# Maxima in the step of their scores, the exponential first on ScalarE, and the last row factors one ffn step later

## The chip, the cores and the metric

The kernel runs on the 8 cores of one Trainium2 chip, each core on its own eighth of the batch, with no traffic between cores. The time is that of the slowest core, in device microseconds, median of several runs. Each core has TensorE (PE; its weight loads are listed as PEld), VectorE (DVE), ScalarE (ACT), GpSimd (POOL) and the queue that issues DMAs (SP). Each engine takes its own instructions strictly in the order written and meets the others only at semaphores.

## The reference

x is 64 graphs of 128 nodes by 512 channels; adj is one 128x128 0/1 mask per graph. Cut to what matters:

```python
h = relu(layernorm(x))                       # no gain, no bias
# layer 0 (nodes to edges), mask adj transposed
edge = LN1(attn(q(h), k(h), v(h), adj.T) + h)
# layer 1 (edges to nodes), mask adj
n2   = LN2(attn(q2(h), ek(edge), ev(edge), adj) + h)
out  = x + LN3(n2 + W2 @ gelu(W1 @ n2 + b1) + b2)
# attn: 8 heads of 64; scores * 1/8, -inf where mask is 0, softmax over the row, times values
```

Everything is float32. The large products run as three products of a high and a low part (hi·hi, hi·lo, lo·hi), so each weight and each activation is first split in two.

## The kernel before

A core has 8 graphs in two groups g of 4 (GB = 4). One list of steps is written out by `attention_steps` and `ffn_steps` (L90, L261). Every engine walks the same list and emits its own part of each step, so the list fixes the order on every engine.

A group has two layers of 8 units. A unit is one graph and the four heads of one parity: v = 0..7 inside the layer, graph b = v // 2, parity v % 2. The run number is 2g + layer, 0 to 3. For unit u these steps exist:

- `scores` (PE, L1058): 16 products for both parities of a graph, so it stands once per two units. It waits until the maxima of the pair before have been taken (s_masked).
- `shift` (DVE, L889 and L893): mask the scores and take the row maxima (four pieces), then subtract them. It writes prob[u % 2] and so waits until `pt` of unit u - 2 has read it.
- `exp` (ACT, L747), `pt` (PE, L1067: four transposes), `pt_evac` (ACT, L736: their copy out of PSUM), `av` (PE, L1080: eight products with the values), `norm` (DVE, L901 and L907), `add_h` (POOL, L632: adds h_row). `finish` stands for pt and pt_evac, `values` for av, norm and add_h.
- `ln_row` (DVE L802/L804, then three small POOL instructions L593 to L597): the row factors of a graph; `apply` (ACT, L753) applies them; `h_again` (ACT, L742) recomputes h in h_row for add_h.
- `turn` (PE, L983) transposes a finished row of edges or nodes, `turned` (ACT L692 four times, DVE L820 and L822) applies gain and bias and splits it in two.

Between these stand half tiles of the dense products, `half` (PE, L1014: six products of 512 columns). They are the filling that keeps PE busy while the other engines do a unit. `L0_HALVES` and `L1_HALVES` say how many stand in each unit. What a step does not use follows in the bridge, the stretch after unit 7 and before unit 8.

In group 1 ScalarE and VectorE also prepare the ffn weights in every unit: `prep_hi` (ACT, L769) makes the high part from x_row[i % 2], `prep_lo` (DVE, L925) the low part, and only then may SP load piece i + 2 into the same x_row (`prep_load`, L556). prep_hi stands after the half tiles of a unit, prep_lo near the head of the next one. `PREP_L1` says how many a unit of layer 1 has; in layer 0 there is one.

The order inside unit u (with v > 0) is: scores if v is even, shift(u), prep_lo, pt and pt_evac of u - 1, apply and h_again if v is even, exp(u), the half tiles, prep_hi, av, norm and add_h of u - 1, turn. In the ffn part, step f has gelu, split (DVE, L932 and L934), down (PE, L1023: twelve products), and one prep_hi, prep_lo and prep_load for the first ten f; down(f) needs split(f), and gelu stands first on ScalarE.

Of the kernel before, what the change touches and what calls it, by code (L numbers as in the profile page):

```python
# [79 lines left out]
TILE_NO = {tile: n for n, tile in enumerate(TILES)}  # L80

SCORE_ORDER = tuple((j, par) for j in range(HU) for par in range(2))
L0_HALVES = (2, 1, 2, 1, 2, 1, 2, 1)
L1_HALVES = (3, 2, 2, 2, 2, 2, 2, 3)
PREP_L1 = (0, 1, 2, 1, 2, 2, 0, 2)
FFN_PREPS = PREPS - 12 - sum(PREP_L1)
# [3 lines left out]
def attention_steps(g):  # L90

    out = []

    def turn(*what):
        out.extend([("turn",) + what, ("turned",) + what])

    first, last = g == 0, g == GROUPS - 1
    halves = []
    prep_no = [0, 0]

    def tiles(kinds, gg=g):
        for kind, m in kinds:
            n = TILE_NO[(kind, gg, m)]
            halves.extend([(n, 0), (n, 1)])

    def half(count):
        for n, part in halves[:count]:
            out.append(("half", n, part))
            if part == 1:
                out.append(("evac", n))  # L110
        del halves[:count]

    def finish(unit):
        out.extend([("pt", unit), ("pt_evac", unit)])

    def values(unit):
        out.extend([("av", unit), ("norm", unit), ("add_h", unit)])

    def prep(count):
        for _ in range(count):  # L120
            out.append(("prep_hi", prep_no[0]))
            prep_no[0] += 1

    def prep_lo():
        while prep_no[1] < prep_no[0]:
            out.extend([("prep_lo", prep_no[1]), ("prep_load", prep_no[1] + 2)])
            prep_no[1] += 1

    for u in range(UNITS):
        layer, v = divmod(u, LAYER_UNITS)  # L130
        unit = g * UNITS + u
        run = 2 * g + layer
        if u == 0:
            tiles(L0_TILES)
        if u == LAYER_UNITS:
            if last:
                tiles([("up", t) for t in range(EARLY_UPS)], 0)
            else:
                tiles(FIRST_TILES, 1)
        if v % 2 == 0:  # L140
            out.append(("scores", unit))
        out.append(("shift", unit))
        if u == 6:
            out.append(("turned", "edge", g, 0))
        prep_lo()
        has_prev = v > 0 or (u == 0 and not first)
        if has_prev:
            finish(unit - 1)
        if v % 2 == 0:
            if v >= 4:  # L150
                out.append(("apply", run, v // 2 - 2))
            elif layer == 0 and not first:
                out.append(("apply", run - 1, v // 2 + 2))
        if v % 2 == 0:
            out.append(("h_again", run, v // 2))
        if first and u in (5, 7):
            out.append(("relu_x", (u - 5) // 2))
        out.append(("exp", unit))
        if v in (3, 5, 7):
            out.append(("ln_row", run, (v - 3) // 2))  # L160
        if u == 1 and not first:
            out.append(("ln_row", run - 1, 3))
        if (last and u == 2) or (first and u == LAYER_UNITS + 2):
            out.append(("mask", run + 1))
        if (first and u == LAYER_UNITS) or (last and u == 0):
            out.append(("load_adj", run + 1))
        if first and u in (2, 4):
            out.append(("ln_x", (u - 2) // 2))
        half(L0_HALVES[v] if layer == 0 else 2 if last else L1_HALVES[v])
        if last:  # L170
            prep(1 if layer == 0 else PREP_L1[v])
        if last and u == 7:
            out.append(("load_early",))
        if has_prev:
            values(unit - 1)
        if u == 0:
            out.append(("load_h", run, 1))
            if first:
                out.extend([("load_x", 0), ("load_x", 1)])
        if v >= 2 and v % 2 == 0:  # L180
            if v // 2 + 1 < GB:
                out.append(("load_h", run, v // 2 + 1))
            elif not (last and layer == 1):
                out.append(("load_h", run + 1, 0))
        if first and layer == 1 and v == 4:
            out.extend([("prep_load", 0), ("prep_load", 1)])
        if first and u == UNITS - 1:
            out.append(("keep_stats",))
        if layer == 0 and v in (5, 7):
            out.append(("turn", "edge", g, v // 2 - 2))  # L190
        if u == LAYER_UNITS - 1:

            tiles(BRIDGE_TILES)
            other = ("h", 1) if first else ("n2", 0)

            def load_x(b):
                if first:
                    out.append(("load_x", b))

            def next_x(step, b):  # L200
                if first:
                    out.append((step, b))

            out.append(("turned", "edge", g, 1))
            half(1)
            finish(unit)
            out.append(("apply", run, 2))
            half(2)
            values(unit)
            out.extend([("load_h", run + 1, 1), ("turn", "edge", g, 2), ("ln_row", run, 3), ("turned", "edge", g, 2)])  # L210
            if first:
                out.extend([("turn",) + other + (0,), ("turn",) + other + (1,)])
            load_x(2)
            load_x(3)
            prep_lo()
            half(2)
            out.append(("apply", run, 3))
            half(1)
            out.append(("turn", "edge", g, 3))
            if last:  # L220
                out.extend([("turn",) + other + (0,), ("turn",) + other + (1,)])
            out.append(("turned", "edge", g, 3))
            if last:
                prep(2)
            half(3)
            out.extend([("turned",) + other + (0,), ("turned",) + other + (1,)])
            prep_lo()
            next_x("ln_x", 2)
            next_x("ln_x", 3)
            half(2)  # L230
            next_x("relu_x", 2)
            next_x("relu_x", 3)
            if last:
                turn(*other, 2)
            half(2)
            if first:
                turn(*other, 2)
            if last:
                turn(*other, 3)
            half(2)  # L240
            if first:
                turn(*other, 3)
            else:
                prep(2)
            half(3)
    if last:
        prep_lo()

        tiles([("up", EARLY_UPS), ("up", EARLY_UPS + 1)], 0)
        for i, (n, part) in enumerate(halves):  # L250
            if i == 1:
                finish(unit)
                out.append(("apply", run, 2))
            elif i == 2:
                values(unit)
            out.append(("half", n, part))
    assert last or not halves
    return out


def ffn_steps():  # L261

    out = []
    for f in range(GROUPS * FT):
        g, t = divmod(f, FT)
# [12 lines left out]
            out.append(("down", f))  # L278
        if f == 0:
            out.append(("ln_row", 3, 3))  # L280
        if f == 1:
            out.append(("apply", 3, 3))
        if f < FFN_PREPS:
            i = f + PREPS - FFN_PREPS
# [24 lines left out]
def program_steps():  # L309
    out = []  # L310
    for g in range(GROUPS):
        out.extend(attention_steps(g))
    preps = [s[1] for s in out if s[0] == "prep_hi"]
    assert preps == list(range(PREPS - FFN_PREPS))
    return out + ffn_steps()
# [864 lines left out]
```

## Time and profile before

| What | Value |
|---|---|
| time, median of 3 runs (range) | 406.09 us (405.07 to 406.11) |
| the profiled execution's own time | 406.05 us |
| its span, slowest core (core 6) | 404.1 us |
| spans of the 8 cores | 402.0 to 404.1 us |
| PE, PEld busy | 390.0, 327.3 us |
| DVE, ACT, POOL busy | 234.1, 175.4, 101.0 us |
| mean granted TensorE clock, all cores | 0.995 to 0.999 |

A span is counted from the first to the last instruction; the time of the execution is 1.95 us longer than the longest span. A busy PE is not PE at its peak: the products are pipelined, each record is longer than the distance to the next one, and so a short stop shows as less idle time than the distance between the starts. Where a stop matters it is therefore read from starts. Times in rows count from the start of the span of the core named. The whole-kernel strips of the page show PE at 9 tenths in all slices but the first two and the last.

### The profile page before, as it was taken

How to read it: one execution, taken by the hardware profiler on the slowest of the kernel's cores; microseconds unless marked ns; L12 is line 12 of the kernel's file. 1: busy time of each engine (PE TensorE's matmuls, PEld its weight loads, DVE VectorE, ACT ScalarE, POOL GpSimd, SP SyncE). 2: the span in 40 equal slices, each digit the busy share in tenths (PEclk: the TensorE clock that was granted, in tenths of full speed). 3: DMA queues.
4: the chain of work that ended last, by engine and by line, in shares of the span. 5: the costliest groups of instructions: out<-in, count | busy, mean ns of one | idle time of the engine just before them, and what ended most of it. 6: DMA issues, size and time to landing. Idle time of an engine off the chain costs nothing. (4 is left out here: it accounts for less than half of the span.)

```text
span 404.1 us, 6060 instructions; the slowest of 8 cores (402.0 to 404.1 us)
## 1 busy us (share of the span) xinstructions
PE 390.0 (97%) x2132; PEld 327.3 (81%) x2132; DVE 234.1 (58%) x624; ACT 175.4 (43%) x312; POOL 101.0 (25%) x151
## 2 busy tenths in 40 slices
PE   8699999999999999999999999999999999999993
PEld 8478888878888888887888888788888888888882
DVE  3726777561455478965457765763892766322266
ACT  3437456735244557766735676532420111111032
POOL 3310033321022222231002322001970128900002
PEclk9999999999999999999999999999999999999997
DMA  8985001130003134261113412326300014000002
GB/s 189 317 247 185 2 27 28 28 105 0 2 26 94 63 106 107 81 188 47 54 52 93 115 57 78 105 78 131 105 0 0 28 52 114 18 0 0 2 0 104
DMA packets 18317, 30.55 MB, mean 76 GB/s; under 512 B 2032, under 2 KB 4080, under 8 KB 18288
## 3 DMA queue, kind: packets, MB, share of 16 engines
q1 hardware_dynamic: 18288, 30.18, 26.2%
q8 instruction: 17, 0.28, 0.3%
q14 instruction: 12, 0.10, 0.1%
HBM read 27.03 MB, written 3.15 MB: 75 GB/s over the span
## 5 line engine op out<-in xcount | busy, mean ns | idle before, releaser
L632 POOL TENSOR_TENSOR row<-row,h_row 128x256 f32<-128x256 f32 x32 | 23.9, 747 | 133.2 <-DVE row L907 133.2
L780 ACT ACTIVATE proj_k<-bank,bias_up 128x512 f32<-128x512 f32 x24 | 16.6, 691 | 79.6 <-PE bank L1014 79.6
L1014 PE MATMUL bank<-hT_hi,w_q_hi 128*128 128x512 f32 x96 | 39.6, 413 | 2.2 <-DVE w_q_lo L828 1.9
L1014 PE MATMUL bank<-hT_hi,w_q_lo 128*128 128x512 f32 x96 | 37.7, 392 | 0.0
L1014 PE MATMUL bank<-hT_lo,w_q_hi 128*128 128x512 f32 x96 | 37.4, 390 | 0.0
L932 DVE CAST act_hi<-proj_k 128x512 fp32r<-128x512 f32 x24 | 14.8, 617 | 36.7 <-PE bank L1023 36.1
L736 ACT ACTIVATE probT<-bank 128x512 f32<-128x512 f32 x32 | 19.1, 597 | 29.9 <-PE bank L1067 29.7
L889 DVE CUSTOM_DVE_ANT_0 prob<-bank,mask 128x128 f32<-128x128 f32 x128 | 29.4, 285 | 4.3 <-PE bank L1058 4.3
L747 ACT ACTIVATE prob<-prob 128x512 f32<-128x512 f32 x32 | 20.0, 626 | 22.9 <-DVE prob L893 22.9
L901 DVE RECIPROCAL recip<-bank 128x4 f32<-128x4 f32 x32 | 5.6, 176 | 34.6 <-PE bank L1080 34.4
L893 DVE TENSOR_TENSOR prob<-prob,peak 128x512 f32<-128x512 f32 x32 | 23.8, 745 | 1.1
L1014 PEld LDWEIGHTS bank<-hT_hi,w_q_hi 128*128 128x128 f32 x96 | 18.1, 188 | 6.5 <-issue 2.3
L934 DVE TENSOR_TENSOR act_lo<-proj_k,act_hi 128x512 fp32r<-128x512 f32 x24 | 22.5, 936 | 0.8
L1014 PEld LDWEIGHTS bank<-hT_hi,w_q_lo 128*128 128x128 f32 x96 | 18.0, 188 | 4.1
L1067 PE MATMUL bank<-ident,prob 128*128 128x128 f32 x128 | 20.1, 280 | 0.9 <-ACT prob L747 0.9
L1014 PEld LDWEIGHTS bank<-hT_lo,w_q_hi 128*128 128x128 f32 x96 | 18.1, 189 | 3.1
L1014 PE MATMUL bank<-hT_hi,w_k_hi 128*128 128x512 f32 x48 | 19.4, 404 | 0.0
L1014 PE MATMUL bank<-hT_hi,w_k_lo 128*128 128x512 f32 x48 | 18.8, 391 | 0.0
L1014 PE MATMUL bank<-hT_lo,w_k_hi 128*128 128x512 f32 x48 | 18.7, 389 | 0.0
L1080 PEld LDWEIGHTS bank<-val_v,probT 128*128 128x128 f32 x128 | 16.7, 191 | 1.3
L1080 PEld LDWEIGHTS bank<-val_ev,probT 128*128 128x128 f32 x128 | 16.7, 191 | 1.3
L1067 PEld LDWEIGHTS bank<-ident,prob 128*128 128x128 f32 x128 | 14.5, 145 | 3.6 <-ACT prob L747 1.2
(196 smaller groups left out, 1033.7 us busy)
## 6 DMA issues: line engine op xcount, KB each, us to landing
x_row<-in_ffn_w SPq DMA_DIRECT2D x32, 256.0 KB, 2.8
h_row<-in_x SPq DMA_DIRECT2D x18, 256.0 KB, 2.9
val_v<-in_x SPq DMA_DIRECT2D x8, 256.0 KB, 3.9
x_row<-in_x SPq DMA_DIRECT2D x6, 256.0 KB, 3.7
proj_q<-in_w_v SPq DMA_DIRECT2D x4, 256.0 KB, 7.4
proj_ek<-in_w_q SPq DMA_DIRECT2D x1, 1024.0 KB, 12.5
val_ev<-in_w_k SPq DMA_DIRECT2D x1, 1024.0 KB, 13.6
proj_q<-in_w_q SPq DMA_DIRECT2D x1, 1024.0 KB, 10.9
```

Source lines behind the costliest of these rows:

```text
L632: nc.gpsimd.tensor_tensor(dst, dst, parity_heads(h_row[b % 2][:, :], par), ALU.add).then_inc(s_add, 1)
L736: nc.scalar.activation(probT[:, :], ps_probT[:, :], ACT.Copy).then_inc(s_pt_evac, 1)
L747: nc.scalar.activation(prob[unit % 2][:, :], prob[unit % 2][:, :], ACT.Exp, scale=SCALE).then_inc(s_exp, 1)
L780: nc.scalar.activation(act_f(f), ps_tile[n % 2][:, :], ACT.Gelu, bias=bias_up[:, t:t + 1]).then_inc(s_gelu, 1)
L889: masked = nc.vector.tensor_tensor_reduce(dst[:, j, :], src[:, j, :], mask[layer][:, v // 2, :], 1.0, LOWEST, ALU.add, ALU.max, peak[:, un ...
L893: nc.vector.tensor_tensor(dst, dst, peak[:, unit % 2, :].unsqueeze(2).broadcast_to([P, HU, P]), ALU.subtract).then_inc(s_shift, 1)
L901: nc.vector.reciprocal(recip[:, par, :], src[:, :, HD]).then_inc(s_recip, 1)
L932: nc.vector.tensor_copy(hi, act_f(f)).then_inc(s_act_hi, 1)
L934: nc.vector.tensor_tensor(lo, act_f(f), hi.bitcast(F32), ALU.subtract).then_inc(s_act, 1)
L1014: last = nc.tensor.matmul(ps_tile[n % 2][:, :], lhsT, rhs, start=(k == 0 and i == 0), stop=(k == KT - 1 and i == 2))
L1067: last = nc.tensor.transpose(ps_probT[:, j * P:(j + 1) * P], prob[unit % 2][:, j * P:(j + 1) * P], ident[:, :])
L1080: last = nc.tensor.matmul(ps_av[par][:, j * HV:(j + 1) * HV], probT[:, j * P:(j + 1) * P], (val_ev if layer else val_v)[:, b, 2 * j + par, ...
```

## The change

In `attention_steps`: `shift` of an even unit v = 2, 4, 6 and the scores of its pair move from the head of that unit into the unit before it (v = 1, 3, 5), just ahead of its half tiles; only v = 0 keeps both at its head. `shift` of an odd unit moves to the head of the even unit before it. `exp(u)` moves in front of apply and of relu_x, right behind pt_evac (at v = 0 it stays behind them). `h_again` moves from v = 2b to v = 2b + 1, behind the exponential. In group 1 unit 6 has one half tile instead of two, and the bridge has two instead of one between apply(run, 3) and the turn of edge row 3; the rest follows by itself. In `ffn_steps` the last apply stands in step 2 instead of 1.

```diff
-L0_HALVES = (2, 1, 2, 1, 2, 1, 2, 1)
+L0_HALVES = ((2, 1, 2, 1, 2, 1, 2, 1), (2, 1, 2, 1, 2, 1, 1, 1))
@@ attention_steps
+        if v == 0:
+            out.append(("scores", unit))
+        if v == 0:
+            out.append(("shift", unit))
         if v % 2 == 0:
-            out.append(("scores", unit))
-        out.append(("shift", unit))
+            out.append(("shift", unit + 1))
         if u == 6:
             out.append(("turned", "edge", g, 0))
         prep_lo()
         has_prev = v > 0 or (u == 0 and not first)
         if has_prev:
             finish(unit - 1)
+        if v:
+            out.append(("exp", unit))
         if v % 2 == 0:
             if v >= 4:
                 out.append(("apply", run, v // 2 - 2))
             elif layer == 0 and not first:
                 out.append(("apply", run - 1, v // 2 + 2))
-        if v % 2 == 0:
+        if v % 2 == 1:
             out.append(("h_again", run, v // 2))
+        if v == 0:
+            out.append(("exp", unit))
         if first and u in (5, 7):
             out.append(("relu_x", (u - 5) // 2))
-        out.append(("exp", unit))
...
-        half(L0_HALVES[v] if layer == 0 else 2 if last else L1_HALVES[v])
+        if v in (1, 3, 5):
+            out.extend([("scores", unit + 1), ("shift", unit + 1)])
+        half(L0_HALVES[g][v] if layer == 0 else 2 if last else L1_HALVES[v])
...
             out.append(("apply", run, 3))
-            half(1)
+            half(2 if last else 1)
             out.append(("turn", "edge", g, 3))
...
-            half(3)
+            half(len(halves))
@@ ffn_steps
-        if f == 1:
+        if f == 2:
             out.append(("apply", 3, 3))
```

## Rows read from the trace of the kernel before

**Rows 1.** The page, part 1: busy time and instructions of TensorE.
```profile
PE 390.0 (97%) x2132; PEld 327.3 (81%) x2132; DVE 234.1 (58%) x624; ACT 175.4 (43%) x312; POOL 101.0 (25%) x151
```
**Rows 2.** Waits of TensorE, core 6: us in total, times, longest.
```profile
PE bank L1067 <- ACT prob L747: 0.9, 2, 0.5
```
**Rows 3.** Timeline, TensorE, core 6, run 3: start, us, engine, line.
```profile
224.76 1.00 PE L1080 MATMUL bank<-val_ev,probT 128*128 128x65 f32 x8
226.25 0.66 PE L1067 MATMUL bank<-ident,prob 128*128 128x128 f32 x4 [0.49 <-ACT prob L747]
```
**Rows 4.** Timeline, ScalarE, core 6, run 3, v = 4.
```profile
223.16 0.63 ACT L769 ACTIVATE w_q_hi<-x_row 128x512 fp32r<-128x512 f32 x1 [2.79 <-DMA x_row<-in_ffn_w]
...
224.17 0.80 ACT L753 ACTIVATE row<-row,ln_row 128x512 f32<-128x512 f32 x1
...
225.58 0.62 ACT L747 ACTIVATE prob<-prob 128x512 f32<-128x512 f32 x1
```
**Rows 5.** Windows, core 3: busy of PE, PEld, DVE, ACT, POOL; clock; DMA.
```profile
220.00:230.00 10.00, 10.00 (x74) 8.68 (x75) 7.55 (x31) 6.63 (x12) 2.56 (x6) 1.00 0.54 108
```
**Rows 6.** Timeline, TensorE, core 6, bridge of group 1.
```profile
177.92 1.00 PE L1080 MATMUL bank<-val_v,probT 128*128 128x65 f32 x8
178.75 0.61 PE L983 MATMUL bank<-ident,row 128*128 128x128 f32 x4
...
183.10 0.39 PE L1014 MATMUL bank<-w_ev_hi,eT_lo 128*128 128x512 f32 x1
184.23 0.66 PE L983 MATMUL bank<-ident,row 128*128 128x128 f32 x4 [0.75 <-ACT row L753]
```
**Rows 7.** Timeline, ScalarE and TensorE, core 6, ffn steps 1 to 2.
```profile
250.52 0.82 ACT L753 ACTIVATE row<-row,ln_row 128x512 f32<-128x512 f32 x1 [3.85 <-POOL ln_row L597]
...
252.50 0.39 PE L1023 MATMUL bank<-w_ek_hi,act_lo 128*128 128x512 f32 x1
253.70 0.50 PE L1023 MATMUL bank<-w_ek_hi,act_hi 128*128 128x512 f32 x1 [0.81 <-DVE act_lo L934]
```
**Rows 8.** Timeline, TensorE, core 6: one pair of units, one block of scores.
```profile
155.72 1.00 PE L1080 MATMUL bank<-val_v,probT 128*128 128x65 f32 x8
156.65 1.16 PE L1058 MATMUL bank<-proj_k,proj_q 64*128 64x128 f32 x16
...
158.47 0.39 PE L1014 MATMUL bank<-hT_lo,w_q_hi 128*128 128x512 f32 x1
...
161.00 1.00 PE L1080 MATMUL bank<-val_v,probT 128*128 128x65 f32 x8
161.84 0.61 PE L1067 MATMUL bank<-ident,prob 128*128 128x128 f32 x4
...
162.51 0.39 PE L1014 MATMUL bank<-w_v_lo,hT_hi 128*128 128x512 f32 x1
...
164.51 0.61 PE L983 MATMUL bank<-ident,row 128*128 128x128 f32 x4
165.04 1.16 PE L1058 MATMUL bank<-proj_k,proj_q 64*128 64x128 f32 x16
...
203.00 1.16 PE L1058 MATMUL bank<-proj_ek,proj_q 64*128 64x128 f32 x16
...
204.43 0.39 PE L1014 MATMUL bank<-hT_lo,w_q_hi 128*128 128x512 f32 x1
```
**Rows 9.** Timeline, ScalarE, core 6, around turned edge rows of group 1.
```profile
166.83 0.60 ACT L736 ACTIVATE probT<-bank 128x512 f32<-128x512 f32 x1
...
179.40 1.50 ACT L692 ACTIVATE proj_ek<-bank,col 128x128 f32<-128x128 f32 x4 [1.64 <-PE bank L983]
```
**Rows 10.** Timeline, VectorE, core 6, run 3, v = 2: first piece, next instruction.
```profile
212.29 0.29 DVE L889 CUSTOM_DVE_ANT_0 prob<-bank,mask 128x128 f32<-128x128 f32 x1 [0.37 <-PE bank L1058]
...
213.86 0.68 DVE L925 TENSOR_TENSOR w_q_lo<-x_row,w_q_hi 128x512 fp32r<-128x512 f32 x1
```
**Rows 11.** Tile x_row, 203 to 247 us: landing time of its loads.
```profile
DMA to landing us min/median/max: 2.6/2.8/3.8
```

## The prediction

> **What bounds the kernel now.** I read the busy times first: TensorE is busy for 390.0 of the 404.1 us of the slowest core, VectorE for 58% and ScalarE for 43% [rows 1]. So nothing that merely shortens or reorders VectorE or ScalarE work can pay, unless it ends a stop of TensorE. The whole question is how many stops TensorE has after its start-up, which of them the change touches, and which new ones it makes. The list of TensorE's waits shows few stops: the transposes `pt` wait for the exponential twice, 0.9 us in all [rows 2]. A record of TensorE is longer than the distance to the next one, so I size each stop by starts.
>
> *Run 3, v = 5.* Eight `av` products take 0.84 us from first start to the start of `pt` when nothing is late (161.00 to 161.84, [rows 8]). At 224.76 it is 1.49 us [rows 3]: a stop of 0.65. The record shows 0.49 of it as idle, 0.16 less. The second such stop, at v = 7, has 0.9 - 0.49 = 0.41 to 0.44 idle, so about 0.6. ScalarE shows why at v = 4: it waited 2.79 us for a load of ffn weights, then did the copy out of PSUM, then apply and h_again, 225.58 - 224.17 = 1.41 us, and only then the exponential [rows 4]. The stop varies with the loads: core 3 has TensorE busy for the whole 10 us in the same stretch [rows 5].
>
> *Bridge of group 1.* The dense products start 0.23 us apart: in [rows 8], `pt` at 161.84 to the edge turn at 164.51 is 2.67, less 0.84 of `av` leaves 1.83, and the five products from 162.51 to there take 1.83 - 0.67 = 1.16. The last product starts at 183.10, the turn of edge row 3 at 184.23 [rows 6]: 1.13 - 0.23 = 0.90 us of stop, ended by apply.
>
> *Ffn step 2.* 252.50 to 253.70 [rows 7]: 1.20 - 0.23 = 0.97 us of stop. Ahead of it ScalarE stood 3.85 us in front of the last apply, because GpSimd's row factors were late, with gelu(2) queued behind.
>
> The sum of these stops is 0.65 + 0.60 + 0.90 + 0.97 = 3.1 us, and that is all that there is to win.
>
> **The change, part by part.**
>
> *Last apply one step later: -0.97.* ScalarE does prep_hi and gelu(2) in the 3.85 us in which it stood. VectorE then has the parts of gelu(2) as soon as down(0) frees their buffer, about 2.7 us (twelve products) ahead of down(2). Apply is wanted only by a turn eight steps later. What is late next is gelu(3), behind apply: apply ends at 251.34 as before, one prep_hi and gelu(3) take 1.2 more, 252.6, the two splits 1.1, 253.8. Down(3) would start at 252.73 + 2.7 = 255.4. The margin is 1.6 us.
>
> *One half tile from unit 6 into the bridge of group 1: -0.90.* From `av` of unit 7 to the turn is a chain through norm, add_h, the row factors and apply: 184.23 - 177.92 = 6.31 us [rows 6]. TensorE's own work over it is 6.31 - 0.90 = 5.41. One half tile more is 6 x 0.23 = 1.38, so 6.79, more than 6.31: the stop goes, with 0.5 to spare.
>
> *Exponential ahead of apply, h_again in odd units, maxima earlier: -1.25.* In run 3 the exponential comes 1.41 us earlier behind the copy, more than the 0.65 and 0.60 that it was late. Its input is ready: the maxima of unit u are now taken in step u - 1. This is worth 0 where the loads come well, as in [rows 5], and up to 1.8 on another core. I take core 6's 1.25, since it is the slowest.
>
> *Scores moved between `pt` and the half tiles: +0.6.* The same 16 products run, only their neighbours differ. Start to start, in [rows 8], a pair before is: av to scores 0.93, scores through pt to the second product 1.82, av to pt 0.84, pt to the second product 0.67, sum 4.26. After: 0.84 + 0.67 for the even unit; 0.84, then pt to scores, which the trace has only as turn to scores (the same transposes) 0.53, then scores to the second product 1.43, for the odd one, sum 4.31. That is 0.05 a pair, for three pairs in each of four runs 12 x 0.05 = 0.6 us. The bounds are 0 (no change of any distance) and 1.3 (0.11, the distance of two transposes or `av` products, for each of the 12).
>
> The Trainium skill, "TensorEngine Tiling (Array Packing)", Key Properties, says that a change of tiling mode drains TensorE. The scores are the only products that use 64 rows. By that rule the number of changes is what counts, two for each block before and after, and the term would be 0 and the time 0.6 us lower. I go by the rows, as the distances differ with the neighbour.
>
> *Cover lost in unit 6 of group 1: +0.45.* Before, the edge turn at the end of unit 5 is followed by scores and two half tiles. Now `pt` of unit 5 follows at once, one half tile, and `av`. But the list puts the ScalarE part of the turned row ahead of the copy of `pt`. ScalarE starts 0.65 after the turn (178.75 to 179.40, [rows 6, 9]), takes 1.50, and the copy 0.60 [rows 9]: `av` may start at +2.75. TensorE is there at about 0.45 (four transposes; 0.53 if scores follow) + 1.83 = 2.28. That is a stop of 0.45 us. Bounds: 0 if ScalarE is faster to the turn, 1.0 if it comes as late as at 166.83, 2.32 after the turn at 164.51 ([rows 8, 9]). The same place in group 0 has two half tiles and no stop.
>
> *Waits added.* In even units VectorE now waits at the head for `pt` of the same step; low parts, evacuations of value tiles and norm queue behind it. `pt` has no scores in front of it any more, so the maxima begin about 0.6 us after the head of the unit instead of 1.2. In odd units they wait for the scores, ready about 1.8 after the head, and ahead of norm, whose `av` ends at 4 or later; they end by 4.2. Norm is wanted by TensorE only two units on. Of the moved steps none issues a DMA. SP's and GpSimd's steps keep their order, and SP's waits on maxima are met earlier.
>
> *Ffn weight loads in run 3.* One set of maxima with its subtraction occupies VectorE for 213.86 - 212.29 = 1.57 us [rows 10]. In odd units it no longer stands ahead of the low parts, so those loads go out 1.6 us earlier; in even units it still does. I followed the loop load, high part, low part, load with 2.8 us to landing [rows 11]. The copy of `pt` then ends 1.5, 1.3 and 0.4 us ahead of `av` at v = 3, 5 and 6. It costs nothing, but v = 6 is thin, because the 1.1 us of scores no longer stand ahead of its `pt`.
>
> *Sum.* -0.97 - 0.90 - 1.25 + 0.6 + 0.45 = -2.07. The profiled execution took 406.05, its span and 1.95 around it, and agrees with the median of 406.09. 406.05 - 2.07 = **404.0 us**.
>
> **Rivals.**
>
> *A. The run 3 stops only change their name.* ScalarE is late because of the load, not because of apply; then the copy of `pt` is late for `av` where the exponential was late for `pt`. For: the wait of 2.79 us [rows 4], and the missing score block in v = 4 and 6. Against: two half tiles stand between `pt` and `av`, 0.67 + 11 x 0.23 = 3.2 us. The gain of 1.25 is gone: 404.0 + 1.25 = 405.2.
>
> *B. The two costs are not there.* ScalarE reaches the turned row early and the distances around the scores stay. 404.0 - 0.6 - 0.45 = 402.9. For it speaks the skill's rule above; against it [rows 8].
>
> *C. Slower.* The weight loop of run 3 becomes the bound. In even units VectorE waits for `pt`, takes 1.57 us of maxima, and only then frees x_row. If loads take the 3.8 us of [rows 11] instead of 2.8, each of the four units with two pieces (v = 2, 4, 5, 7) ends 1.0 later than the one before let it, 4.0 in all; with the margin of 0.4 used up, `av` of v = 6 and the first gelu stand 3.6 us: 404.0 + 3.6 = 407.6. It decides from the point where the second load of v = 5 lands more than 0.4 us after I have it. Against it: the odd units give the loop 1.6 us back each, more than the 1.0 taken.
>
> *D. Nothing measurable.* The row chain into edge row 3 and gelu(2) are caught by a second wait right behind; only the run 3 stops go: 406.05 - 1.25 + 1.05 = 405.85.
>
> **Chances.** Forecast 0.56, A 0.17, B 0.15, C 0.06, D 0.06. A change within 0.3% is what a measurement of this kernel can't tell from none, so faster means under 404.87. Faster: 0.56 + 0.15 + 0.02 of A = 0.73. Same: 0.15 of A + 0.06 of D + 0.01 of C = 0.22. Slower 0.05. The low end is B, 402.8; the high end takes in A and the unit 6 stop at its bound, 405.6; beyond are D, C and a little of the rest, under 0.2.
>
> **What would show it.** In the trace after: `pt` has no wait for L747 in run 3; L983 has none for L753 in the bridge of group 1; L1023 has none for L934 at the start of the ffn; ScalarE's wait in front of the last apply is shorter by prep_hi and gelu(2). The L1080 of unit 5 in group 1 shows a wait of about half a microsecond for L736. Scores to the next dense product start 1.43 us apart 3 times in each run. I am wrong if `av` (L1080) waits for L736 in run 3, if L769 waits more for loads than before, or if a new stop stands where GpSimd or VectorE was not late before.

## The result: 404.19 us, and where the time went

The changed kernel takes 404.19 us (median of 13 runs, 403.34 to 405.43) where the kernel before, run beside it, takes 406.03 (13 runs, 405.07 to 407.05). The ratio is 0.9961, 95% interval 0.9952 to 0.9971: 1.84 us less, against a forecast of 2.07. The profiled execution took 404.34.

The page after, head, part 1 and the clock line of part 2, answers to [rows 1]:

```profile
span 402.2 us, 6060 instructions; the slowest of 8 cores (400.1 to 402.2 us)
...
PE 390.6 (97%) x2132; PEld 326.8 (81%) x2132; DVE 234.2 (58%) x624; ACT 174.5 (43%) x312; POOL 105.8 (26%) x151
...
PEclk9899999999999999999999999999999999999999
```

The work is the same: 2132 products, 390.6 us of TensorE against 390.0. What shrank is the time in which TensorE stands. The lines of after stand 8 lower in the file: `pt` is L1075, `av` L1088, dense products L1022, ffn L1031, turns L991, copy L744, exponential L755, h_again L750, apply L761.

All waits of TensorE from 50 us on, core 6, the core of [rows 2] (us in total, times, longest):

```profile
PE bank L1088 <- ACT probT L744: 0.3, 1, 0.3
```

and on core 7, now the slowest:

```profile
PE bank L1088 <- ACT probT L744: 0.8, 2, 0.5
```

The wait of `pt` for the exponential, that of the turn for apply and that of the ffn product for act_lo are gone. One wait is on both cores, a second only on core 7.

**How I measured the stops.** A record of TensorE overlaps the next start, so the column of waits understates a stop by about 0.16 us. I therefore took, on each of the eight cores, the time D from the start of the first scores to the start of the last product, and the start-to-start distances in it. Whatever exceeds the usual distance of the same neighbours by over 0.15 us is a "stop"; D less the stops is "rest", the time of TensorE's work with its ordinary neighbours. This leaves out the start-up, which is not the change's: over the thirteen profiled executions scores begin at 39.0 to 42.5 us, differently from core to core and run to run, and that spread has a large part in which core is slowest. In the table D, stops and rest are medians over the cores of one profiled execution, the time and the ratio are those of the timed runs.

| kernel | time us | ratio to before (95%) | D | stops | rest |
|---|---|---|---|---|---|
| before | 406.03 | 1 | 355.9 | 3.22 | 352.6 |
| changed | 404.19 | 0.9961 (0.9952-0.9971) | 354.0 | 0.67 | 353.2 |
| e1 apply later, alone | 404.25 | 0.9975 (0.9963-0.9986) | 354.3 | 1.76 | 352.4 |
| e2 half tile, alone | 405.00 | 0.9994 (0.9984-1.0003) | 355.3 | 2.71 | 352.5 |
| e3 exponential ahead, alone | 404.23 | 0.9981 (0.9969-0.9993) | 354.9 | 2.42 | 352.5 |
| e4 all but the scores | 403.00 | 0.9945 (0.9930-0.9959) | 353.3 | 0.72 | 352.6 |
| e5 scores and maxima alone | 407.57 | 1.0025 (1.0005-1.0046) | 356.5 | 2.75 | 353.7 |
| e6 changed, turned row later | 405.06 | 0.9976 (0.9959-0.9993) | 354.9 | 1.65 | 353.2 |
| e7 changed, preps spread | 404.17 | 0.9953 (0.9934-0.9972) | 353.8 | 0.66 | 353.2 |
| e8 both of e6, e7 | 405.13 | 0.9974 (0.9954-0.9993) | 354.7 | 1.53 | 353.2 |
| e9 changed, once more | 403.46 | 0.9950 (0.9933-0.9967) | 353.8 | 0.67 | 353.2 |
| e10 scores not moved, preps spread | 402.96 | 0.9930 (0.9903-0.9957) | 353.0 | 0.60 | 352.4 |
| e11 changed, half tile from unit 4 | 402.75 | 0.9932 (0.9905-0.9959) | 353.5 | 0.24 | 353.2 |

Each ratio is against the kernel before on the same chip: one chip for e1 to e4, one for e5 to e8, one for e9 to e11. The kernel before itself took between 405.05 and 406.15 there, so ratios are compared, not times. Some executions, of the kernel before and of e1, e2, e3, e5, e8 and e9, ran with cores at a lower granted clock and took 424 to 461 us; they count in the medians of the time column (e5 has 407.22 without them) but not in the ratios. On most cores without a stop of their own D agrees to 0.1 us, at worst to 0.3. The intervals of the ratios are 0.0019 to 0.0054 wide, 0.8 to 2.2 us, so where two variants lie closer than that, what is said of them rests on D and the stops of one profiled execution each.

In before the stops are 0.90 (bridge of group 1) and 0.97 (ffn) on all cores, 0.24 in the bridge of group 0 on all cores, and around 224.8 and 235 us between 0 and 1.0 each, by core; core 5 also has one of 0.44 at `av`, at 233.8. The changed kernel has 0.24, one of 0.43 at about 168 us on all cores, and at 233 to 235 us one of 0.31, 0.92 and 0.69 on cores 3, 4 and 7 only. Stops fell by 2.55 in the median, rest rose by 0.6.

**The 0.43, in unit 6.** Timeline of the changed kernel, core 7 (start, us, engine, line); it answers to [rows 8, 9]:

```profile
165.92 0.61 PE L991 MATMUL bank<-ident,row 128*128 128x128 f32 x4
166.36 0.60 PE L1075 MATMUL bank<-ident,prob 128*128 128x128 f32 x4
...
166.57 1.50 ACT L700 ACTIVATE proj_ek<-bank,col 128x128 f32<-128x128 f32 x4 [1.17 <-PE bank L991]
...
167.95 0.61 ACT L744 ACTIVATE probT<-bank 128x512 f32<-128x512 f32 x1
...
167.96 0.40 PE L1022 MATMUL bank<-w_v_hi,hT_lo 128*128 128x512 f32 x1
...
168.61 1.11 PE L1088 MATMUL bank<-val_v,probT 128*128 128x65 f32 x8 [0.26 <-ACT probT L744]
```

ScalarE reaches the turned row 0.65 after the turn and stays on it, so the copy of `pt` begins 2.03 after the turn. The last product starts at 167.96; `av` would follow at 168.19 and comes at 168.61, 2.69 after the turn. Forecast were 2.28 and 2.75.

**The neighbours of the scores.** Timeline of the changed kernel, core 7, one block of scores in its new place; it answers to [rows 8]:

```profile
161.94 0.61 PE L1075 MATMUL bank<-ident,prob 128*128 128x128 f32 x4
162.48 1.16 PE L1066 MATMUL bank<-proj_k,proj_q 64*128 64x128 f32 x16
...
163.91 0.40 PE L1022 MATMUL bank<-w_v_lo,hT_hi 128*128 128x512 f32 x1
```

From `pt` to the scores is 0.54 and from there to the second product 1.43; 0.53 and 1.43 were forecast. The other distances of the pair are 0.84, 0.67 and 0.84, in all 4.31 where it was 4.26.

**The bridge.** Same kernel and core:

```profile
182.68 0.82 ACT L761 ACTIVATE row<-row,ln_row 128x512 f32<-128x512 f32 x1 [2.46 <-POOL ln_row L605]
...
183.77 0.39 PE L1022 MATMUL bank<-w_ev_hi,eT_lo 128*128 128x512 f32 x1
184.01 0.60 PE L991 MATMUL bank<-ident,row 128*128 128x128 f32 x4
```

Product to turn is 0.24, where it was 1.13 [rows 6]. Apply ends at 183.50, 0.51 ahead of the turn; 0.5 was forecast.

### The profile page after: what moved, and what is told of

Read it like the earlier page. It is cut to its first block and busy times, and to the rows that moved or that the text cites. A ratio compares the mean times of both kernels' runs of the same rounds, so it can differ in the third digit from the quotient of the medians.

```text
span 402.2 us, 6060 instructions; the slowest of 8 cores (400.1 to 402.2 us)
## 1 busy us (share of the span) xinstructions
PE 390.6 (97%) x2132; PEld 326.8 (81%) x2132; DVE 234.2 (58%) x624; ACT 174.5 (43%) x312; POOL 105.8 (26%) x151
## 5 line engine op out<-in xcount | busy, mean ns | idle before, releaser
L640 POOL TENSOR_TENSOR row<-row,h_row 128x256 f32<-128x256 f32 x32 | 25.8, 806 | 139.7 <-DVE row L915 139.7
L1022 PE MATMUL bank<-hT_hi,w_q_hi 128*128 128x512 f32 x96 | 39.7, 413 | 0.3 <-POOL w_q_lo L614 0.3
L1022 PE MATMUL bank<-hT_hi,w_q_lo 128*128 128x512 f32 x96 | 37.6, 392 | 0.0
L1022 PE MATMUL bank<-hT_lo,w_q_hi 128*128 128x512 f32 x96 | 37.5, 390 | 0.0
L744 ACT ACTIVATE probT<-bank 128x512 f32<-128x512 f32 x32 | 19.1, 597 | 31.7 <-PE bank L1075 31.5
L755 ACT ACTIVATE prob<-prob 128x512 f32<-128x512 f32 x32 | 20.0, 626 | 11.9 <-DVE prob L901 11.9
L901 DVE TENSOR_TENSOR prob<-prob,peak 128x512 f32<-128x512 f32 x32 | 22.1, 692 | 1.1
L1022 PEld LDWEIGHTS bank<-hT_hi,w_q_hi 128*128 128x128 f32 x96 | 18.1, 189 | 4.9 <-POOL w_q_lo L614 1.0
L1022 PEld LDWEIGHTS bank<-hT_hi,w_q_lo 128*128 128x128 f32 x96 | 18.0, 188 | 4.1
L1022 PEld LDWEIGHTS bank<-hT_lo,w_q_hi 128*128 128x128 f32 x96 | 18.1, 188 | 3.1
L1022 PE MATMUL bank<-hT_hi,w_k_hi 128*128 128x512 f32 x48 | 19.5, 406 | 0.0
L1075 PE MATMUL bank<-ident,prob 128*128 128x128 f32 x128 | 19.4, 274 | 0.0
L1022 PE MATMUL bank<-hT_hi,w_k_lo 128*128 128x512 f32 x48 | 18.8, 391 | 0.0
L1022 PE MATMUL bank<-hT_lo,w_k_hi 128*128 128x512 f32 x48 | 18.7, 390 | 0.0
L1088 PEld LDWEIGHTS bank<-val_ev,probT 128*128 128x128 f32 x128 | 16.7, 191 | 2.2 <-ACT probT L744 1.0
L1088 PEld LDWEIGHTS bank<-val_v,probT 128*128 128x128 f32 x128 | 16.6, 191 | 1.9 <-ACT probT L744 0.7
L810 DVE BATCH_NORM_STATS2 st_row<-row 128x6 f32<-128x512 f32 x16 | 11.1, 693 | 10.5 <-POOL row L640 10.5
```

Of the source, the lines that this page charges most:

```text
L640: nc.gpsimd.tensor_tensor(dst, dst, parity_heads(h_row[b % 2][:, :], par), ALU.add).then_inc(s_add, 1)
L744: nc.scalar.activation(probT[:, :], ps_probT[:, :], ACT.Copy).then_inc(s_pt_evac, 1)
L755: nc.scalar.activation(prob[unit % 2][:, :], prob[unit % 2][:, :], ACT.Exp, scale=SCALE).then_inc(s_exp, 1)
L810: nc.vector.bn_stats(st, src).then_inc(s_bn, 1)
L901: nc.vector.tensor_tensor(dst, dst, peak[:, unit % 2, :].unsqueeze(2).broadcast_to([P, HU, P]), ALU.subtract).then_inc(s_shift, 1)
L1022: last = nc.tensor.matmul(ps_tile[n % 2][:, :], lhsT, rhs, start=(k == 0 and i == 0), stop=(k == KT - 1 and i == 2))
```

## The experiments

**e1, the last apply one ffn step later, alone.**

```
before   -        if f == 1:
e1       +        if f == 2:
```

> The kernel before with one edit: the last apply stands in ffn step 2 instead of 1. My theory: gelu(2) no longer queues behind apply, the stop of TensorE of 0.97 us at the start of the ffn goes and nothing is late next: -0.97 us, ratio 0.9976. Rival (a second wait is right behind): gelu(3) or a low part stops TensorE one step later, and the gain is under 0.3 us, ratio over 0.999.

Waits of TensorE in e1, core 1, 160 to 260 us:

```profile
PE bank L1067 <- ACT prob L747: 1.3, 2, 0.7
PE bank L983 <- ACT row L753: 0.7, 1, 0.7
```

The other two kinds of stop stand, the ffn's is gone on every core. D fell by 1.6 and the ratio is 0.9975; the single stop is 0.97, 0.9976 of the time. That D fell by more is the varying stops at 224 to 235, which the edit doesn't touch.

**e2, the half tile from unit 6 into the bridge, alone.**

```
-L0_HALVES = (2, 1, 2, 1, 2, 1, 2, 1)
+L0_HALVES = ((2, 1, 2, 1, 2, 1, 2, 1), (2, 1, 2, 1, 2, 1, 1, 1))
-        half(L0_HALVES[v] if layer == 0 else 2 if last else L1_HALVES[v])
+        half(L0_HALVES[g][v] if layer == 0 else 2 if last else L1_HALVES[v])
...
-            half(1)
+            half(2 if last else 1)
...
-            half(3)
+            half(len(halves))
```

> The kernel before with one edit: in group 1 unit 6 has one half tile and the bridge one more ahead of the turn of edge row 3. My theory: that stop of 0.90 us goes, and since the scores still stand between the edge turn and pt in unit 6 (1.6 us more of cover for ScalarE than in the changed kernel), av has no wait for the copy there: -0.90 us, ratio 0.9978. Rival: the stop in unit 6 comes from the one half tile alone and would be here too: then a wait of L1080 for L736 near 168 us of about 0.4 us and only -0.45, ratio 0.9989.

Neither text is right. The bridge's 0.90 went, but a stop of 0.55 came in unit 6 to 7 on all cores, and the ratio is 0.9994. It is not `av` that waits. Timeline of e2, core 4:

```profile
167.03 0.60 ACT L736 ACTIVATE probT<-bank 128x512 f32<-128x512 f32 x1
167.52 0.81 ACT L753 ACTIVATE row<-row,ln_row 128x512 f32<-128x512 f32 x1
168.23 0.80 ACT L742 ACTIVATE h_row<-h_row,ln_cur 128x512 f32<-128x512 f32 x1
168.93 0.62 ACT L747 ACTIVATE prob<-prob 128x512 f32<-128x512 f32 x1
...
168.21 1.00 PE L1080 MATMUL bank<-val_v,probT 128*128 128x65 f32 x8
...
169.60 0.66 PE L1067 MATMUL bank<-ident,prob 128*128 128x128 f32 x4 [0.39 <-ACT prob L747]
```

`av` runs, and the `pt` behind it meets the exponential, which stands behind the turned row, the copy, apply and h_again. Apply and h_again begin 0.70 to 0.71 apart from what follows each, 1.41 together: the same price as in [rows 4]. So the half tile is worth its 0.90 only beside the exponential's new place. That the two edits depend on each other stood in no step of the prediction.

**e3, exponential ahead of ScalarE's other work (h_again into odd units with it), alone.**

```
+        if v:
+            out.append(("exp", unit))
-        if v % 2 == 0:          # h_again
+        if v % 2 == 1:
+        if v == 0:
+            out.append(("exp", unit))
-        out.append(("exp", unit))
```

> The kernel before with the exponential ahead of apply and relu_x and h_again in odd units; scores and maxima stay where they were. My theory: both stops of pt in run 3 go by this alone (the exponential comes 1.4 us earlier, the maxima are ready in time), without the 0.6 us that moved scores cost: -1.2 us on a core like core 6 of before, about -1.0 for the slowest, ratio 0.9975. Rival: it was the earlier maxima that removed them, so pt still waits for L747 in run 3 and the ratio is over 0.999.

Waits of TensorE in e3, core 0, 160 to 256 us, and its ScalarE and TensorE on core 6:

```profile
PE bank L1026 <- DVE act_lo L937: 0.8, 1, 0.8
PE bank L986 <- ACT row L756: 0.8, 1, 0.8
PE bank L1083 <- ACT probT L739: 0.3, 1, 0.3
```

```profile
231.36 0.63 ACT L772 ACTIVATE w_ek_hi<-x_row 128x512 fp32r<-128x512 f32 x1 [0.59 <-DMA x_row<-in_ffn_w]
231.89 0.58 ACT L739 ACTIVATE probT<-bank 128x512 f32<-128x512 f32 x1
...
232.53 1.11 PE L1083 MATMUL bank<-val_ev,probT 128*128 128x65 f32 x8 [0.42 <-ACT probT L739]
```

No `pt` waits any more, with the scores and the maxima where they were. But on five cores `av` stops 0.23 to 0.58 at about 233 us, for the copy, which stands behind a load, and core 0 has one more of 0.19 at 223 us. This is rival A's mechanism, at v = 6 above all. The order of ScalarE alone ends the `pt` stops.

**e4, all edits but the scores and maxima** (e1, e2 and e3 together).

> The whole change without the move of scores and maxima. My theory: all four stops go (3.1 us on core 6 of before), and neither the 0.6 us of the changed neighbours of the scores nor the 0.43 us stop in unit 6 nor the stops of av at v = 6 of run 3 come: -2.9 us, ratio 0.993, about 403.1 us, one microsecond better than the changed kernel. Rival (the moved scores and maxima are what makes the exponential early enough): 404 us or more.

Ratio 0.9945, D 353.3. So the three other edits do the whole gain: with the scores and maxima moved as well, D is 354.0 and 353.8 in the changed kernel's two profiled executions, and its ratio (0.9961, 0.9950) is no better. Stops are 0.72 against 0.67 in the changed kernel, but others: 0.17 at `pt` of unit 6 on seven cores, 0.32 at `av` in the bridge on all cores, 0.34 to 0.38 at 233 us on cores 4 and 5. Rest is 352.6, as in every kernel with the scores unmoved, against 353.2 in the changed one. Why the exponential is near its limit in unit 6 shows on GpSimd, VectorE and ScalarE of e4, core 6:

```profile
165.22 0.74 POOL L635 TENSOR_TENSOR row<-row,h_row 128x256 f32<-128x256 f32 x1
...
165.26 1.25 DVE L896 TENSOR_TENSOR prob<-prob,peak 128x512 f32<-128x512 f32 x1
...
166.53 0.63 ACT L750 ACTIVATE prob<-prob 128x512 f32<-128x512 f32 x1 [0.48 <-DVE prob L896]
```

The subtraction of the maxima takes 1.25 us while GpSimd adds; its mean in the changed kernel is 0.69. The two overlap for 0.70; in five other places on this core the overlap is 0.18 to 0.69 and the subtraction takes 0.73 to 1.24, more where the overlap is longer. With the maxima left late this is on the exponential's path; in the changed kernel they are done a step ahead, and no stop of TensorE is put down to the exponential.

**e5, scores and maxima alone.**

```
-        if v % 2 == 0:          # scores
+        if v == 0:
-        out.append(("shift", unit))
+        if v == 0:
+            out.append(("shift", unit))
+        if v % 2 == 0:
+            out.append(("shift", unit + 1))
...
+        if v in (1, 3, 5):
+            out.extend([("scores", unit + 1), ("shift", unit + 1)])
```

> The kernel before with only the scores and maxima moved (into v = 1, 3, 5); the exponential stays behind apply and h_again, unit 6 keeps two half tiles. My theory: the move by itself costs. TensorE works 0.6 us longer between its stops, and as unit 6 of run 3 no longer has scores, pt of it reaches the late exponential 1.1 us sooner: a stop of L1067 for L747 of 1 to 2 us near 234 us. The stop at v = 5 shrinks, as the loads of the odd units go out earlier. The two stops of 0.90 and 0.97 stay. In all no gain: ratio 1.000 to 1.003. Rival (earlier maxima are what makes the exponential early enough): both stops of pt go, ratio 0.9985 or less.

Slower, 1.0025 (1.0005 to 1.0046). Timeline of e5, core 5:

```profile
233.60 0.63 ACT L774 ACTIVATE w_ek_hi<-x_row 128x512 fp32r<-128x512 f32 x1 [2.28 <-DMA x_row<-in_ffn_w]
234.14 0.58 ACT L741 ACTIVATE probT<-bank 128x512 f32<-128x512 f32 x1
...
234.77 1.10 PE L1085 MATMUL bank<-val_ev,probT 128*128 128x65 f32 x8 [0.77 <-ACT probT L741]
...
235.32 0.80 ACT L747 ACTIVATE h_row<-h_row,ln_cur 128x512 f32<-128x512 f32 x1
236.02 0.62 ACT L752 ACTIVATE prob<-prob 128x512 f32<-128x512 f32 x1
...
236.69 0.66 PE L1072 MATMUL bank<-ident,prob 128*128 128x128 f32 x4 [0.82 <-ACT prob L752]
```

Both kinds of stop stand in a row here: `av` behind the late load, `pt` behind the late exponential. The `pt` stop (0.33 to 0.98 on seven cores) was smaller than expected, the one at v = 5 is gone on all cores, and `av` stops 0.75 and 0.93 on cores 1 and 5. Rest is 353.7, 0.5 over the other kernels with moved scores. Some of it is short waits of `pt` under my 0.15 bound, at v = 6 and 7 of runs 0 and 2; the full cause was not settled.

**e6, the changed kernel with the turned row of unit 6 behind copy, exponential and apply.**

```
-        if u == 6:                                   # ahead of finish(unit - 1)
-            out.append(("turned", "edge", g, 0))
...
+        if u == 6:                                   # behind the exponential
+            out.append(("turned", "edge", g, 0))
```

> The changed kernel with one edit: in unit 6 the turned edge row 0 stands behind pt_evac, the exponential and apply. My theory: the 0.43 us stop of av in unit 6 of group 1 comes from ScalarE's four turned pieces ahead of the copy, so it goes: -0.43 us against the changed kernel, ratio to before 0.995; nothing else wants that row before the bridge. Rival (one half tile is too little whatever stands ahead of the copy): a stop stays near 168 us.

The 0.43 went, and the next `av` stops for 1.30 us on every core; cores 2, 3, 4 and 6 keep stops of 0.23 to 0.67 at 234 us. VectorE and TensorE of e6, core 4:

```profile
170.02 0.43 DVE L828 CAST eT_hi<-proj_ek 128x512 fp32r<-128x512 f32 x1 [0.85 <-ACT proj_ek L700]
170.49 0.69 DVE L830 TENSOR_TENSOR eT_lo<-proj_ek,eT_hi 128x512 fp32r<-128x512 f32 x1
171.09 0.69 DVE L853 TENSOR_TENSOR val_v<-bank,bias_v 128x512 f32<-128x512 f32 x1
...
171.93 1.08 PE L1088 MATMUL bank<-val_v,probT 128*128 128x65 f32 x8 [1.13 <-DVE val_v L853]
```

I had looked for who wants the turned row, and nobody does for long. But its high and low parts are VectorE's, in order, and the evacuation of a value tile is queued behind them. The expectation failed on that queue.

**e7, the changed kernel with the weight pieces of run 3 spread.**

```
-PREP_L1 = (0, 1, 2, 1, 2, 2, 0, 2)
+PREP_L1 = (0, 1, 2, 1, 2, 1, 1, 2)
```

> The changed kernel with PREP_L1 = (0, 1, 2, 1, 2, 1, 1, 2): one of the two weight pieces of v = 5 is prepared in v = 6. My theory: at v = 6 ScalarE waits for the second load with the copy of pt behind it; with one piece it does not, and the stops of av at 233 to 235 us (0.31, 0.92, 0.69 us on cores 3, 4 and 7) go. The slowest core gains about 0.3 us: ratio to before 0.9953. Rival (the wait moves into v = 7, which has two pieces): stops of the same size a unit later, ratio as the changed kernel, 0.996.

The stops at 233 to 235 us are gone on all eight cores, and D is 353.8 to 353.9 on every one. The ratio, 0.9953, is the one expected, but its interval takes in that of the changed kernel, so the 0.3 us is seen in D only. TensorE's waits of e7, core 6, 160 to 260 us:

```profile
PE bank L1088 <- ACT probT L744: 0.3, 1, 0.3
```

What the spreading takes away is seen in the changed kernel, core 4, at v = 6 of run 3:

```profile
230.40 0.64 ACT L777 ACTIVATE w_ek_hi<-x_row 128x512 fp32r<-128x512 f32 x1 [0.36 <-DMA x_row<-in_ffn_w]
...
232.96 0.63 ACT L777 ACTIVATE w_ek_hi<-x_row 128x512 fp32r<-128x512 f32 x1 [1.92 <-DMA x_row<-in_ffn_w]
233.50 0.58 ACT L744 ACTIVATE probT<-bank 128x512 f32<-128x512 f32 x1
...
234.13 1.11 PE L1088 MATMUL bank<-val_ev,probT 128*128 128x65 f32 x8 [0.76 <-ACT probT L744]
```

Tile x_row of the changed kernel, 203 to 247 us, landing times, core 4 and then core 7:

```profile
DMA to landing us min/median/max: 2.5/2.8/5.0
...
DMA to landing us min/median/max: 2.5/3.2/6.4
```

The worst in [rows 11] is 3.8. On core 4 two loads of x_row go out 0.75 us apart (227.15 and 227.90), a load of h_row 0.42 ahead of them; the first lands after 3.2 us and the second after 5.0. On cores 3 and 7, which stop here too, the second lands after 4.5 and 4.9, the three loads having gone out within 1.1 and 1.5 us. The 6.4 of core 7 is an earlier pair, at 218.56 and 219.33, which lands after 4.6 and 6.4; core 0 has 5.8 there and no stop, so a late landing costs only where the cover is thin. In the kernel before the pairs go out 0.60 us apart with h_row 1.35 ahead, and their second load already took 3.0 to 4.8.

**e8, e6 and e7 together.**

> The changed kernel with both edits, the turned row behind and the preparations spread. My theory: all stops but the 0.24 us one in the bridge of group 0 are gone, so what is left against the kernel without the move of scores is the changed neighbours of the scores: from the first scores to the last product it takes 0.6 us more than that kernel, each less its stops. Time about 0.7 us under the changed kernel, ratio to before 0.9945. Rival (moved scores cost nothing): equal to it within 0.1 us, stops taken off.

Same 1.30 as in e6, so the ratio is 0.9974 and not 0.9945. As a run without any stop at v = 6 it also gives rest once more, 353.2 against 352.6 in e4.

**e9, the changed kernel again.**

> The changed kernel once more, unaltered, beside the two that follow on the same chip. All theories: ratio to before 0.995 to 0.997; the 0.43 us stop in unit 6 of group 1 on every core, stops of av at v = 6 of run 3 on two to four cores.

Ratio 0.9950. The 0.43 is on all cores again, and at 233 us only core 3 stops, 0.52, where two to four cores were expected. So the stop of unit 6 belongs to the program, and that of run 3 to the luck of the loads, which core it hits included.

**e10, e4 with the preps spread and, in odd units, h_again ahead of the exponential.**

> The kernel without the move of scores and maxima, with three further edits to its list: PREP_L1 = (0, 1, 2, 1, 2, 1, 1, 2), and h_again in odd units ahead of the exponential, where ScalarE waited 2.0 us for the maxima. My theory: no stop of av at v = 6 of run 3, and the 0.32 us stop of av in the bridge of group 1 goes, as ScalarE is 0.7 us earlier at the copy; the 0.16 us stop of pt in unit 6 stays. From first scores to last product about 352.95 us on every core, against 353.83 at best for the changed kernel. Ratio to before 0.993, under the changed kernel by 1.0 us or more. Rival (the start-up and the slowest core's loads hide differences of this size): within 0.3 us of the changed kernel.

0.9930. The 0.32 in the bridge went, and D is 353.0 as expected; but unit 6 keeps 0.31 to 0.48 by core, not 0.16. On five cores it is `pt`, on three `av`. Waits of TensorE in e10, core 2, 160 to 260 us, then ScalarE, core 0:

```profile
PE bank L1070 <- ACT prob L750: 0.2, 1, 0.2
```

```profile
164.35 0.63 ACT L772 ACTIVATE w_k_hi<-x_row 128x512 fp32r<-128x512 f32 x1 [0.90 <-DMA x_row<-in_ffn_w]
164.89 1.49 ACT L695 ACTIVATE proj_ek<-bank,col 128x128 f32<-128x128 f32 x4
166.26 0.60 ACT L739 ACTIVATE probT<-bank 128x512 f32<-128x512 f32 x1
```

On core 2 `pt` waits for the exponential, and the exponential 1.06 us for VectorE's maxima, as in e4; on core 0 a load holds up the turned row and with it the copy, and `av` stops for 0.36. Cores 1 and 5 also stop at `av` at 240 us, 0.35 and 0.25, with the copy behind a load of v = 7: that is e7's rival, which e7 itself did not show. In the changed kernel the maxima are done a step ahead; that this cover is what its moved scores give for their 0.6 is argued from these traces and has no experiment of its own.

**e11, the changed kernel with preps spread and the bridge's extra half tile taken from unit 4.**

```
-L0_HALVES = ((2, 1, 2, 1, 2, 1, 2, 1), (2, 1, 2, 1, 2, 1, 1, 1))
+L0_HALVES = ((2, 1, 2, 1, 2, 1, 2, 1), (2, 1, 2, 1, 1, 1, 2, 1))
-PREP_L1 = (0, 1, 2, 1, 2, 2, 0, 2)
+PREP_L1 = (0, 1, 2, 1, 2, 1, 1, 2)
```

> The changed kernel with PREP_L1 = (0, 1, 2, 1, 2, 1, 1, 2) and the half tile taken from unit 4 instead of unit 6 of group 1. My theory: the 0.43 us stop needs both the turned row ahead of the copy and one half tile only; unit 4 has one half tile but no turned row, unit 6 two half tiles, so neither stops, and the bridge is as in the changed kernel: 353.4 us from first scores to last product, 0.43 less than with the preparations spread alone, on every core. Rival (one half tile in an even unit is too little cover for the copy in any case): a stop of L1088 for L744 of 0.3 us or more near 160 us.

402.75 us, 0.9932 (0.9905 to 0.9959). All waits of TensorE in e11, core 2, over the whole span:

```profile
PE bank L1039 <- POOL ident L595: 1.6, 1, 1.6
PE bank L1022 <- DVE hT_lo L830: 0.8, 1, 0.8
PE bank L1022 <- DVE w_v_lo L836: 0.5, 1, 0.5
PE bank L1022 <- DVE w_q_lo L836: 0.3, 1, 0.3
PE bank L1022 <- POOL w_q_lo L614: 0.3, 1, 0.3
```

All five are of the start-up. Behind it TensorE stands nowhere but for the 0.24 of the first bridge; unit 4 has no turned row to hide. D is 353.4 to 353.5 on all cores. This and e10 have the lowest ratios; their times are 0.2 us apart and can't be told from each other, and e4's interval overlaps both.

## Why the prediction was right, and where it missed

The forecast was 404.0 and the time 404.19, inside 402.8 to 405.6. Step by step:

- *Apply later, -0.97.* Right: e1 takes away just this stop. ScalarE's wait ahead of apply fell from 3.85 [rows 7] to 3.06 on core 6. In the changed kernel no ffn product stops on any core, so down(3) was never short.
- *Half tile, -0.90.* The size and the margin (0.51) were right in the changed kernel. The independence was not: e2 shows that alone it gains 0.90 and pays 0.55 at `pt`.
- *Exponential ahead, -1.25.* Right for core 6, where both stops are gone. That core 6 was the core to go by was luck: it was the slowest by its start-up (first scores at 41.35 us, the latest of the eight), and its two stops, 1.27 together, lie near the median of cores that range from 0.31 to 1.80. e3 shows that the order on ScalarE does it; e5 shows that moved scores and maxima without it make the kernel slower.
- *Scores' neighbours, +0.6.* Right: rest rose from 352.6 to 353.2. The distances behind the sum are the ones forecast, 4.31 for 4.26 a pair. Rest is 352.4 to 352.6 in all six kernels with unmoved scores and 353.2 in the six that have moved scores and the new order of ScalarE. The reading that only the number of mode changes counts, the first half of rival B, would give no rise; the measurement decides against that use of the Trainium skill's drain rule ("TensorEngine Tiling (Array Packing)", Key Properties). No run here shows whether the array drains; the number of changes alone doesn't price them.
- *Unit 6, +0.45.* 0.43 on all cores, by the steps forecast.
- *Weight loads, 0.* This is the term that was mis-sized. The order of events was right and v = 6 was called thin, but I let every load land in 2.8 us, the median. The new order put three loads within 1.1 to 1.5 us, and the last of them landed after 4.5 to 5.0 on the cores that stopped. The margin of 0.4 was gone on three cores of eight: 0.31, 0.92 and 0.69. So one of the prediction's own signs of being wrong is there, `av` waiting for the copy in run 3. Rival A had this mechanism, and a part of it came true; rival C's price did not, as nothing piles up from unit to unit. The landing time should have come from loads issued as closely as these would be, and the kernel before had it: 3.0 to 4.8 us for the second of a pair.
- *"That is all there is to win."* Also not quite: 0.24 in the first bridge was overlooked, as a stop of 0.24 by starts hardly shows in the list of waits.

On core 6 the terms sum to -2.67 of stops; it had 3.36 and has 0.67, -2.69; D fell there by 2.02, with the 0.6 in it. The median time fell 0.23 less than forecast. That is of the size of the stop on core 7, the slowest of the profiled execution, and of the start-up's spread between runs; how much is due to which was not separated.

## What to carry to other kernels

When an instruction is moved, ask on every engine that it uses what is queued behind it, not only who wants its result: e6 lost 1.3 us to an evacuation that had nothing to do with the moved row. A stop filled with work taken from elsewhere opens the next-thinnest place there, so choose the giver by what its cover was for: unit 4 could give a half tile where unit 6 could not, and that choice took D from 353.8 (e7) to 353.5. And ask of each part what it earns: the moved scores and maxima cost 0.6 us of rest, and the kernel without them (e4) has the shorter D. And single edits don't add up: e2 alone gained nothing, since it needed e3.

## What the runs showed that I had not expected

- Loads of 256 KB issued by themselves land in 2.4 to 2.9 us; the last of three that go out within 0.9 to 1.5 us took 3.9 to 6.4 in the changed kernel and 3.1 to 5.7 in e9, the same kernel again. Issuing earlier is not the same as landing earlier.
- VectorE's 128x512 f32 subtraction took 1.25 us where an f32 addition on GpSimd overlapped it for 0.70 us, against a mean of 0.69.
- A block of 64-row scores costs 0.05 us more or less by which 128-row work stands beside it, and twelve such places are visible in D, since D repeats to 0.1 us on most cores.
- All eight cores kept a mean granted clock of 0.994 to 0.999 in the first profiled execution of the changed kernel, with TensorE 97% busy. The start-up varies more than any stop that the change left: 39.0 to 42.5 us to the first scores over all profiled executions, against 0.92 us for the largest such stop.
